# Attention's transposes of the probabilities, moved one step back and to the front of the step

### What does this kernel compute?

```python
h = _layernorm(x) * (1 + ca) + sa
q = h @ Wq; k = h @ Wk; v = h @ Wv
scores = where(allowed, einsum(q, kcat) / sqrt(128), -1e30)
out = einsum(softmax(scores), vcat)
x = x + ga * (out @ Wo)
h = _layernorm(x) * (1 + cb) + sb
x = x + gb * down(silu(gate(h)) * up(h))      # weights in fp8
```

### What does the change do?

The transposes of item `it` stood in step `it + 2`, behind the scores and the first part of the dense work; now they stand in step `it + 3`, ahead of the scores. The product with the values and its eviction move by one step. ScalarE's copy of item m - 3 now stands ahead of the exponential of item m, where that of item m - 2 stood. The three `s_p` buffers, the two banks of scores and the one bank of transposes are as they were.

```diff
         for m in range(NSL):
             todo = PLAN[m]
+            if 3 <= m < 259:
+                it = m - 3
+                nb = key_blocks(it // 4 % 16)
+                e.wait_ge(at_nm, it + 1)
+                if it >= 1:
+                    e.wait_ge(at_te, it)
+                for b in range(nb):
+                    mm = e.transpose(
+                        bank(4).bitcast(BF16)[:, b * 128:(b + 1) * 128],
+                        s_p[:, it % 3, b * 128:(b + 1) * 128], id_bf[:, :])
+                mm.then_inc(at_tr, 1)
             if m < 256:
...
             if todo:
                 dense(*todo[0])
-            if 2 <= m < 258:
-                it = m - 2
-                (the same transposes)
             for part in todo[1:]:
                 dense(*part)
-            if m >= 6 and (m - 6) % 4 == 0 and m - 6 < 256:
-                k = (m - 6) // 4
+            if m >= 7 and (m - 7) % 4 == 0 and m - 7 < 256:
+                k = (m - 7) // 4
@@ VectorE, eviction of the product with the values
-            if m >= 7 and (m - 7) % 4 == 0 and m - 7 < 256:
-                k = (m - 7) // 4
+            if m >= 8 and (m - 8) % 4 == 0 and m - 8 < 256:
+                k = (m - 8) // 4
@@ ScalarE, copy of the transposes, then the exponential of item m
-        for m in range(258):
-            if m >= 2:
-                it = m - 2
+        for m in range(259):
+            if m >= 3:
+                it = m - 3
```

### What did one profiled run look like?

One profiled execution on the slowest core, in us unless ns is written; L12 is line 12 of the kernel. 1 busy time (PEld: TensorE's weight loads), 2 busy tenths in 40 slices (PEclk: granted clock), 3 DMA queues, 4 the chain that ended last, 5 costly groups with the idle time before them and its releaser, 6 DMA issues.

```text
span 2729.7 us, 43626 instructions; the slowest of 8 cores (2720.9 to 2729.7 us)
## 1 busy us (share of the span) xinstructions
PE 2615.7 (96%) x14884; PEld 1269.1 (46%) x14884; DVE 1631.6 (60%) x2551; ACT 834.3 (31%) x1545; POOL 250.6 (9%) x439
## 2 busy tenths in 40 slices
PE   2699999999899999999999999999999999999998
PEld 1354555555544444444444444444444444444443
DVE  2444777777866677763444434344354767676764
ACT  0322767777623342222222222222222101111000
POOL 1002000000000000000000000000000122222222
PEclk9799999999999999999999999999999999999999
DMA  9976344319533564736465464655632787879774
GB/s 182 223 145 102 63 82 75 63 32 151 128 145 146 142 97 58 113 58 69 52 66 63 56 71 46 67 60 60 100 50 35 228 223 218 237 203 248 214 192 134
DMA packets 91396, 320.70 MB, mean 117 GB/s; under 512 B 12336, under 2 KB 37040, under 8 KB 79536
## 3 DMA queue, kind: packets, MB, share of 16 engines
q0 software_dynamic: 45824, 184.68, 43.6%
q1 hardware_dynamic: 45360, 133.25, 14.8%
HBM read 425.98 MB, written 89.13 MB: 189 GB/s over the span
## 4 chain that ended last, share of the span: by engine, by line
PE 91%; DVE 2%; issue 2%; ACT 2%; DMA 2%; another core or an unknown queue 1%; DVEq 0%; SPq 0%; ACTq 0%; POOLq 0%
PE PSf L962 63%; PE PSf L844 8%; PE PSf L835 7%; PE PSf L943 2%; PE PSf L928 2%; PE PSf L810 2%; PE PSf L819 2%; PE PSf L906 2%; DMA xs<-x 1%; PE PSf L731 1%; ACT s_p L1833 1%; PE PSf L767 1%; PE PSf L916 0%; DMA ws<-wmod 0%
## 5 line engine op out<-in xcount | busy, mean ns | idle before, releaser
L962 PE MATMUL PSf<-s,tw 128*128 128x512 bf16 x1536 | 362.8, 379 | 0.0
L962 PE MATMUL PSf<-h2b,gu 128*128 128x512 bf16 x1536 | 362.8, 379 | 0.0
L962 PE MATMUL PSf<-h2b,tw 128*128 128x512 bf16 x1536 | 355.3, 379 | 3.0 <-DVE h2b L1402 3.0
L1451 DVE TENSOR_TENSOR PSf<-PSf,p5s 128x512 f32<-128x512 f32 x128 | 89.0, 696 | 310.8 <-ACT PSf L1869 310.7
L1883 ACT ACTIVATE sy<-PSf,gsus 128x512 bf16<-128x512 f32 x192 | 131.4, 687 | 458.3 <-PE PSf L962 255.1
L962 PEld LDWEIGHTS PSf<-h2b,tw 128*128 128x128 bf16 x1536 | 150.1, 98 | 183.6 <-issue 3.7
L962 PEld LDWEIGHTS PSf<-h2b,gu 128*128 128x128 fp8e4 x1536 | 150.3, 98 | 181.2
L962 PEld LDWEIGHTS PSf<-s,tw 128*128 128x128 bf16 x1536 | 150.3, 98 | 181.2
L1853 ACT COPY PSf<-PSf 128x512 f32<-128x512 f32 x128 | 73.0, 570 | 516.4 <-PE PSf L962 516.4
L844 PE MATMUL PSf<-wos,at 128*128 128x512 bf16 x1024 | 226.1, 379 | 0.0
L1358 DVE TENSOR_REDUCE negmax<-PSf 128x1 f32<-128x640 f32 (+4 forms) x256 | 188.3, 736 | 49.5 <-PE PSf L916 47.9
(11 more groups left out here) (130 smaller groups left out, 3255.7 us busy)
## 6 DMA issues: line engine op xcount, KB each, us to landing
f<-fz SPq DMA_DIRECT2D x64, 768.0 KB, 10.2
yt<-y POOLq DMA_DIRECT2D x128, 256.0 KB, 7.0
y<-yt POOLq DMA_DIRECT2D x128, 256.0 KB, 6.5
wb<-wmod POOLq DMA_DIRECT2D x12, 2048.0 KB, 15.8
fz<-fst SPq DMA_DIRECT2D x192, 128.0 KB, 3.8
x1c<-x SPq DMA_DIRECT2D x16, 1024.0 KB, 4.8
y<-x1c SPq DMA_DIRECT2D x16, 1024.0 KB, 3.8
gu<-gw POOLq DMA_DIRECT2D x48, 256.0 KB, 9.8
```

What stands on the lines that cost most here:

```text
L962: mm = e.matmul(bank(b), w[kc], act[kc], start=(begin and kc == 0), stop=(end and kc == last), skip_group_check=True)
L1451: e.tensor_tensor(bank(1 + 4 * i), bank(1 + 4 * i), p5s[:, i, :], ALU.add).then_inc(wx_d, 1)
```

### How fast was the old version?

| | before |
|---|---|
| median of 3 runs | 2729.22 us (2728.74 to 2729.51) |
| profiled execution, slowest core's span | 2731.26 us, 2729.7 us |
| TensorE busy | 2615.7 us (96%) |
| VectorE, ScalarE busy | 1631.6 us (60%), 834.3 us (31%) |
| of that in 550 to 700 us: TensorE, VectorE, ScalarE | 147.05, 120.32, 109.09 us of 150 |
| chain that ended last | TensorE 91% |

### Did it help?

Change in run time: +1.2%.

The changed kernel is slower: three executions took 2760.4, 2760.8 and 2763.8 us, where the kernel before took 2729.0 (median); the ratio is 1.012, with a 95% interval of 1.010 to 1.0139, or some 33 us. The chances gave 0.13 to this, and the time lies outside the range. A few executions of this kernel and of the experiments were disturbed (the clock of part of the chip was lower); they are left out, and of a profile in which part of the chip was slower only the other cores are read.

The account below looks back on a forecast made before the run. TensorE was taken to bound the attention, busy 147 of 150 us. Winning back 7.6 us of waits less about 5 of new ones gained some 2.5, giving 2726.5 us, range 2719 to 2733.

Parts of the forecast that it names:

- two old waits of TensorE: Attention, 265 to 700 us: 5.0 us for exponentials before scores, 2.6 for normalised probabilities before transposes; both should nearly vanish.
- the loop that would take their place: Attention: scores, reduction, exponential, copy emptying bank 4 before the next transposes; 2.7 us, against 2.2 us covered in column steps.
- the size of the new waits: Attention: TensorE's new waits for the copy that empties bank 4, estimated at 4 to 6 us in all.
- steps of column work as a minority: Attention: some three in sixteen steps stall about 0.5 us each, half of them covered by a value product.
- slower case: Ordinary attention steps: VectorE's evictions delay the reduction, 0.1 us in half of 256 steps, adding 13 us: 2737; slower 0.13.
- TensorE's own sequence hardly changes: Attention steps without a value product: transposes follow the same dense work as before; no work is removed.

### Why was the prediction wrong?

The prediction was 2726.5 us (2719 to 2733), most likely no change; the kernel took 2760.4 to 2763.8.

**What held.** It said that the two old waits of TensorE in the attention, scores for exponentials and transposes for normalised probabilities, would nearly vanish. They did: 15.7 us of these two kinds before (250 to 780 us) and 2.2 us after. It also named the loop that would take their place. The copy that empties the only PSUM bank for transposes now stands on ScalarE behind the exponential of a later item, and that one behind scores and reduction. It put the loop at 2.7 us; in the profile after, scores that end at 627.37 us let the transposes that wait for it start at 630.06, 2.69 us on.

**The step that failed: the size of the new waits.** They were put at 4 to 6 us and measured 35.7 us, in 57 places. The prediction took steps of column work as a minority, half of them covered by the product with the values, and let each uncovered one stall 0.5 us. As written, these terms already make more: three steps in sixteen are 48 of 256, and half of them at 0.5 us are 12 us. (Its slower case has a slip too: 13 us on 2726.5 are 2739.5, not 2737.) The timeline gives three corrections.

- The columns fill steps 13, 14 and 15 of sixteen, in most of the groups of sixteen that have any. The change moves the product from step 14, in their midst, to step 15, behind both stalls. A stretch of columns loses 1.84 us as a rule (0.59 and 1.25), and the eleven up to 700 us sum to 20.0 us, 22 waits of 0.9 us in the mean. In the one group whose columns come a step earlier (715 to 721 us) the product does stand in their midst, and the second wait is absent.
- The second of the two is 1.25 us because VectorE's evictions of a product and a projection held up the reduction, by about 1 us. The prediction named such evictions as its way to be slower, but put them in ordinary steps. With the projections' evictions put off by a step one such wait was 0.66 us, yet the whole kernel still took 2761.2 and 2762.9 us: all its waits for the copy were 42.4 us, and TensorE was busy 5.2 us less.
- Steps with four projection matmuls and no columns were left out, as if they covered the loop; as a rule two of four wait, 0.25 to 0.30 us each, 6.2 us in all. The steps from 700 us on, the last of them with little dense work, give 9.4 us.

**The step that was missing: the clock.** The prediction said that in a step without a product TensorE's own sequence hardly changes; the product's own move, and any loss of clock, stand in its sum at nothing. Behind nine of the eleven stretches of columns up to 700 us the granted clock now falls to 0.50, the lower level, for example from 274 to 280 us, right behind 2 us in which TensorE was busy for 0.46 and the clock began to fall. The 14,884 TensorE instructions take 13.8 us longer. The Trainium skill's page "TensorE: Matmul & The Clock Gate", section "A second HAM failure mode: psum-queue depth-cycling", describes such a swing between half and full clock when TensorE pauses briefly and often between groups of matmuls. The rows agree in part: the clock falls behind such stretches with waits, but the sum of the waits does not decide it. The kernel before with ScalarE's new order alone waits 56.4 us and is busy 6.8 us longer than the kernel before; the changed kernel with ScalarE's old order waits 23.8 us and is busy 15.3 us longer.

**The main cause, and what shows it.** The change is slower by 33 us since it makes two things worse at once: TensorE waits some 21 us more, and a lower clock makes its work some 14 us longer. The waits are for ScalarE's copy out of bank 4, and ScalarE's new order makes them: 35.7 us in the changed kernel, 0.7 us with the old order alone put back. About half of the clock's part goes with the product's later step: with the product alone put back 7.0 of the 13.8 us are gone, and done alone in the kernel before the later step makes 6.2 to 9.1 us of longer work. What makes the other half was not shown.

| product's step | ScalarE's order | TensorE's waits, 250 to 780 us | TensorE busy | time |
|---|---|---|---|---|
| 4k + 6 | copy first (kernel before) | 16.9 | 2615.7 | 2729.0 |
| 4k + 6 | exponential first, alone | 56.4 | 2622.5 | 2774.8, 2778.5 |
| 4k + 7 | exponential first (the change) | 37.9 | 2629.5 | 2760.4 to 2763.8 |
| 4k + 7 | copy first, rest of the change | 23.8 | 2631.0 | 2753.6 to 2756.8 |
| 4k + 6 | exponential first, rest of the change | 49.8 | 2622.5 | 2769.3 to 2770.6 |
| 4k + 7, alone | copy first | 24.5 (core 1) | 2621.9 (core 1) | 2748.5 to 2753.1, 2766.6 |

With ScalarE's old order put back, the waits for the copy fall from 35.7 to 0.7 us, but the two old waits come back larger (23.1 us), the clock's loss stays and the time falls by only some 7 us. With the product put back, busy time is 2622.5 us, but the waits are 49.8 us and the time 2769.3 to 2770.6 us. Done alone in the kernel before, ScalarE's new order costs 47 us and the later product 19 to 23, so the two do not add up to the 33 of both: under ScalarE's new order the later step makes the waits for the copy smaller (35.7 us, and 47.2 with the product put back).

That the clock hangs on what stands around the columns is borne out by moving them: ahead of the last projection, with the product still late, the clock is 0.98 to 1.00 in place of 0.93 to 0.98, the waits for the copy 28.0 us, and the loss 13 us of 33. What is left there is waits: on core 7, as slow as any and with all its matmuls on record, 12.9 us more than before, with only 0.7 us more of busy time. But the product's step is not all: with VectorE's evictions of the projections put off, and the product as late, the busy time fell by 5.2 us too.

**What stays open.** The loop closes over one bank of transposes. The Trainium skill's page "Perfetto Trace Analysis", section "Matmuls", has independent groups rotate through different PSUM banks, so that the eviction of one overlaps the next. The waits for the copy agree with it; a second bank was not tried, as all eight banks are in use in the attention (two pairs for the scores, one bank for the transposes, one for the product, two for the dense work). What decides whether the clock falls behind a given stretch is open as well: of the eleven, two with the same waits of 0.59 and 1.25 us kept full clock.

### What carries over to other kernels?

A wait that gets slack is only half of the account: write down the new loop, and then walk it through the leanest steps of the plan one after another, with the neighbours that they really have, rather than multiply an average stall by a share of steps. When a long matmul group moves by a step, look at which lean stretch it used to break up; in this kernel that changed both the waits and the clock. With a single buffer between two engines, put the instruction that frees it ahead of long work in its consumer's order: in this kernel the reverse alone cost 47 us.

### What did the runs show of the hardware?

In a kernel that is 95% busy, waits that sum to about two microseconds within three steps of columns can be followed by several microseconds at the lower level: 0.50 from 274 to 280 us. Over the kernel this makes 13.8 us, two thirds of what the added waits themselves cost. And more waiting need not cost more clock: with 49.8 us of waits TensorE was busy 6.8 us longer than in the kernel before, with 23.8 us it was busy 15.3 us longer, and at 306 and at 630 us waits of 0.59 and 1.25 us were followed by full clock (1.00).
